# One-hots in a ring of six, three banks for sums and three for projections, a gather ring of six, in the forward stage of a two-layer graph kernel

## The chip, the cores and the metric

The kernel runs on one core of one Trainium2 chip. The metric is the device time in microseconds (us), as the median of three runs. The core has five engines that run their own instruction streams and meet through semaphores: PE (TensorE, matmuls), DVE (VectorE), ACT (ScalarE), POOL (GpSimd, which here issues the gathers) and SP (SyncE, which here issues the plain transfers). Matmul results land in PSUM, which has eight banks of 512 float32 columns for each of the 128 partitions. DVE and ACT can read them there.

## The reference

Two graph layers run over 3125 nodes with 256 features and 100000 edges, sorted by their destination node. The first layer is a gated message layer. The second has one weight matrix for each of 16 relations and for each direction, and it is the one that this change touches:

```python
def _typed_pass(feat, W, bias, src_idx, dst_idx, etypes, norm_per_edge, n):
    proj = jnp.einsum('ni,rio->rno', feat, W)
    m = proj[etypes, src_idx] + bias
    m = m * norm_per_edge[:, None]
    return segment_sum(m, dst_idx, num_segments=n)
...
m_forward = _typed_pass(feat, Wf, forward_bias, src, dst, etypes, norm_f, n)
m_backward = _typed_pass(feat, Wb, backward_bias, dst, src, etypes, norm_b, n)
s = feat @ loop_weight
return s + s + self_bias + m_forward + m_backward
```

## The kernel before

Edges are cut into 196 supertiles of 512 (four rows of 128). Nodes are cut into 25 blocks of 128. A segment sum over a supertile is four matmuls: a one-hot matrix, built by DVE by comparing destination numbers with the numbers of a block, times the four rows of messages. The sum is added by DVE to the accumulator `acc` of the block. Where a supertile reaches into further blocks, a further one-hot, four more matmuls and a further add follow for each of them.

The program has these stages, with their times in the profiled execution:

1. Node table and first layer, to 1432 us.
2. Forward projections, 1432 to 1750 us. PE multiplies the 25 blocks with the forward weights, two relations at a time. So there are 8 rounds q = 0 to 7 (the code and this text call a round a relation, though it holds two) of 25 projections. Each projection is six matmuls of 512 columns (`project`, L819) into one of five PSUM banks (`pslots`, number b % 5). ACT copies it to one of five staging buffers in SBUF (`evacuate`, L260), and SP stores it to memory (`store_projections`, L351). Semaphores: PE counts `s_proj`, ACT counts `s_pev[n]` and SP's transfers `s_pst[n]` for staging buffer n.
   - The first round runs together with the normalisation of the nodes in groups of five blocks (`node_group`, L607, on ACT; the loop at L1232 on DVE; the loop at L839 on PE). PE transposes the five blocks of a group and then projects them. In its `node_group(g)`, ACT normalises the blocks of group g-1, copies the high half of their transposes (`transposed_high`, L588) and evacuates the projections of group g-2.
   - At the start of every later round ACT first converts the weights of the next round (`weights_high`, L600). They come by a transfer that SP issues only after the last store of the round before (`relations`, L358). The evacuations of the round stand behind that in ACT's stream.
3. Forward stage, 1750 to 2794 us. POOL gathers the projected rows of each edge from memory, four indirect transfers for a supertile (L476), each followed by a small copy of the next indices (L455). The rows land in a ring of eight buffers (`gbuf`, RF = 8). A supertile's gather waits until the sum of supertile s-7 is done (L468). Meanwhile PE projects with the backward weights, one projection between two sums (L859 to L869). The sums alternate between the two banks of `pa`, the one-hots between two buffers, and DVE builds a one-hot one supertile ahead of the add (L1366, L1367). DVE also sorts the edges by source here, in pieces (`sort_region`).
4. Backward stage, from 2799 us: the same with the backward projections.

Nothing in this program is set by a planner. Each engine's order is the order in which its code is written.

Of the kernel before, what the change touches and what calls it, by code (L numbers as in the profile page):

```python
# [12 lines left out]
P = 128  # L13
# [5 lines left out]
J = 4  # L19
# [25 lines left out]
RF = 8  # L45
# [3 lines left out]
assert (ST - GS) % RS == 0 and (ST - GS) % (2 * RF) == 0 and 2 * QS % RF == 0  # L49


def gnn_program(nc, x, dst_l, src_l, typ_l, ea_t, W1, b1, W2, b2, Wg, bg, gamma, beta,
# [9 lines left out]
    with ctx:  # L62
# [6 lines left out]
        def sem(name):  # L69
# [21 lines left out]
        rows_b = sb("rows_b", [P, 4 * H])  # L91
        fbias_b, sbias_b = rows_b[:, 0:H], rows_b[:, H:2 * H]
# [35 lines left out]
                + [rows_a[:, :], ws[:, 1, :, :].bitcast(F32).rearrange("p c f -> p (c f)"), rows_b[:, :],  # L128
                   ws[:, 0, :, :].bitcast(F32).rearrange("p c f -> p (c f)")]]
# [33 lines left out]
        pslots = [pu[:, 0, :], pu[:, 1, :], pg[:, 0:2, :].rearrange("p j f -> p (j f)"),  # L163
                  pg[:, 2:4, :].rearrange("p j f -> p (j f)"), pc[:, 0:2, :].rearrange("p j f -> p (j f)")]
# [238 lines left out]
        def _(pool):  # L403
# [11 lines left out]

            for k in range(3):
# [84 lines left out]
        def _(act):  # L501
# [105 lines left out]
            def node_group(g):  # L607
# [33 lines left out]
        def _(pe):  # L641
# [84 lines left out]
            def products(k, bank, at, parts):  # L726

                keys = onehot if k else onehot0
                todo = [(j, rows) for rows in parts for j in range(J)]
                for n, (j, rows) in enumerate(todo):  # L730
                    _, _, width = rows.shape
                    last = nc.tensor.matmul(pa[:, bank, 0:width], keys[:, at, j, :], rows[:, j, :],  # L732
                                            start=(n == 0), stop=(n == len(todo) - 1))
                return last

            def sum_edges(k, s, par, rows, arrived, w):

                lo, hi, wx = w
                pe.wait_ge(s_oh[k], s + 1)
                pe.wait_ge(*arrived)  # L740
                if past(s, 2):
                    pe.wait_ge(s_add[k], s - 1)
                pe.wait_ge(s_xadd[k], wx + lo + 1)
                products(k, par, par, rows).then_inc(s_agg[k], 1)

            def sum_further(k, par, rows, w):

                lo, hi, wx = w
                with pe.If(hi > lo):
                    with pe.Fori(lo + 1, hi + 1) as b:  # L750
                        pe.wait_ge(s_xadd[k], wx + b)
                        pe.wait_ge(s_xoh[k], wx + b)
                        products(k, 1 - par, 2, rows).then_inc(s_xagg[k], 1)
# [4 lines left out]
            def sum_messages(s, par, w):  # L758
                sum_edges(0, s, par, counted(par), (s_mlo, s + 1), w)

            def sum_messages_further(par, w):
                sum_further(0, par, counted(par), w)

            def sum_projections(k, s, n, rnd, w):
                sum_edges(k, s, n % 2, [gbuf[n]], (s_gath[k][n], 16 * J * (rnd + 1)), w)
                sum_further(k, n % 2, [gbuf[n]], w)
# [52 lines left out]
            def project(q, u, b, d):  # L819

                n = b % 5
                if b >= 5 or past(q, 1):
                    pe.wait_ge(s_pev[n], 5 * q + b // 5)
                if d:
                    nc.tensor.matmul(pslots[n].rearrange("p (r f) -> p r f", r=2), ones_k[:, :],
                                     bias_k[:, 1:2, :].to_broadcast([P, 2, H]), start=True, stop=False)
                for m, (a, c) in enumerate(PARTS):
                    for kk in range(HK):
                        last = nc.tensor.matmul(pslots[n], hT[:, a, kk, b * P:(b + 1) * P], wsp[:, u, c, kk, :],  # L829
# [27 lines left out]
            for n, w in enumerate(windows_of(pe, 0, 0, GS)):  # L857
                sum_projections(1, n, n, 0, w)
# [593 lines left out]
```

## Time and profile before

| | us |
|---|---|
| median of 3 runs (lowest 3864.72, highest 3867.23) | 3866.43 |
| the profiled execution | 3863.81 |
| its span, first to last instruction | 3861.7 |

| engine | busy us | share of the span |
|---|---|---|
| PE | 3215.5 | 83% |
| DVE | 2459.4 | 64% |
| ACT | 993.2 | 26% |
| POOL | 2830.3 | 73% |

A busy share is an average over stages with different limits. So the stage has to be found first, and then the engine that never waits in it. Rows of a timeline give start, duration, engine, line, operation, names, and in brackets the idle time before the instruction and what ended it. Several equal instructions in a row are merged (x12), and their duration then runs from the first start to the last end. All times are from the start of the span.

### The profile page before, as it was taken

What the parts mean: (1) busy time and instruction counts of PE and PEld (TensorE: products, weight loads), DVE (VectorE), ACT (ScalarE), POOL (GpSimd) and SP (SyncE); (2) the same over time, 40 slices, a digit from 0 to 9 for tenths busy, and PEclk for the clock granted to TensorE, in tenths of its full rate; (3) what the DMA queues carried; (4) which work ended last, traced back from release to release, by engine and by line L of the source; (5) the groups of instructions that cost most, each with busy time, mean ns of one, the idle gap of its engine ahead of it and who ended that gap; (6) DMA issues with size and microseconds to landing.
All of it is one profiled execution on the core that took longest, in us unless ns stands there. A gap on an engine that the chain in (4) does not pass through costs nothing.

```text
span 3861.7 us, 76376 instructions
## 1 busy us (share of the span) xinstructions
PE 3215.5 (83%) x21136; PEld 2754.4 (71%) x21137; DVE 2459.4 (64%) x3368; ACT 993.2 (26%) x1538; POOL 2830.3 (73%) x4645
## 2 busy tenths in 40 slices
PE   5999999999999978998767777777766777777775
PEld 4999999999999977886555556566655656655554
DVE  6899999999999998886565652232253344433333
ACT  3555555555555544441111111111110000000000
POOL 2777777777777740007888888888788888888886
PEclk8999999999999999999999999999989999999999
DMA  5666656666665644664555565555533333333333
GB/s 167 174 176 175 177 173 176 174 174 172 173 172 171 172 118 143 209 208 149 158 151 157 157 149 166 156 157 152 150 97 99 99 99 99 99 99 99 99 99 111
DMA packets 322748, 569.93 MB, mean 148 GB/s; under 512 B 73896, under 2 KB 218392, under 8 KB 322584
## 3 DMA queue, kind: packets, MB, share of 16 engines
q0 software_dynamic: 137984, 411.19, 37.9%
q1 hardware_dynamic: 182732, 154.33, 12.4%
q10 hardware_dynamic: 1868, 2.52, 0.2%
q8 instruction: 67, 1.10, 0.1%
q14 instruction: 97, 0.79, 0.1%
HBM read 452.43 MB, written 115.41 MB: 147 GB/s over the span
## 4 chain that ended last, share of the span: by engine, by line
PE 41%; POOL 40%; issue 13%; DVE 1%; DMA 1%; POOLq 1%; ACT 1%; DVEq 0%; SPq 0%; ACTq 0%
POOL hr L491 18%; PE pc L722 14%; POOL fa L476 9%; PE pa L732 6%; PE pu L712 5%; POOL ws L476 4%; PE pg L696 4%; POOL gslot L455 3%; PE pu L704 3%; PE pu L829 3%; PE pg L829 3%; POOL rows_a L476 2%; POOL rows_b L476 2%; PE pc L829 1%; PE pc L684 1%
## 5 line engine op out<-in xcount | busy, mean ns | idle before, releaser
L436 POOL DMA_INDIRECT fa<-ptab,slot x784 | 775.0, 989 | 325.3 <-issue 252.5
L491 POOL DMA_INDIRECT hr<-proj,gslot x784 | 761.1, 971 | 129.7 <-issue 129.3
L476 POOL DMA_INDIRECT fa<-proj,gslot x400 | 388.2, 970 | 300.0 <-issue 299.6
L722 PE MATMUL pc<-ws,hr 128*128 128x256 f32 x4704 | 602.9, 284 | 0.0
L722 PEld LDWEIGHTS pc<-ws,hr 128*128 128x128 f32 x4704 | 569.2, 189 | 0.5 <-issue 0.5
L732 PE MATMUL pa<-fa,onehot 128*128 128x256 f32 x904 | 232.9, 405 | 137.3 <-issue 60.7
L1087 DVE TENSOR_TENSOR acc<-acc,pa 128x256 f32 x196 | 82.2, 419 | 404.4 <-PE pa L732 403.4
L774 PE MATMUL pu<-hr,fa 128*128 128x258 f32 x1056 | 247.4, 387 | 102.7 <-issue 58.6
L732 PEld LDWEIGHTS pa<-fa,onehot 128*128 128x128 f32 x904 | 171.7, 198 | 195.8 <-issue 173.8
L774 PE MATMUL pg<-hr,fa 128*128 128x258 f32 x1040 | 241.6, 384 | 82.7 <-issue 64.8
L1054 DVE SCALAR_TENSOR_TENSOR fa<-pc,base,src_f 128x1024 f32<-128x1024 f32 (+1 forms) x210 | 261.9, 1248 | 75.8 <-issue 66.9
L774 PE MATMUL pa<-hr,fa 128*128 128x258 f32 x1040 | 241.3, 384 | 79.9 <-issue 65.4
L774 PEld LDWEIGHTS pu<-hr,fa 128*128 128x128 f32 x1056 | 197.0, 191 | 151.6 <-issue 73.3
L569 ACT CAST hr<-fa 128x1024 fp32r<-128x1024 f32 x196 | 206.0, 1051 | 328.4 <-DVE fa L1061 328.4
L774 PEld LDWEIGHTS pg<-hr,fa 128*128 128x128 f32 x1040 | 192.8, 189 | 129.7 <-issue 80.9
L774 PEld LDWEIGHTS pa<-hr,fa 128*128 128x128 f32 x1040 | 192.9, 189 | 126.1 <-issue 81.1
L558 ACT ACTIVATE hr<-pu 128x512 fp32r<-128x512 f32 x392 | 213.1, 596 | 252.7 <-PE pu L712 252.7
L1061 DVE TENSOR_TENSOR fa<-fa,pc 128x1024 f32<-128x1024 f32 x196 | 239.4, 1221 | 58.1 <-PE pc L722 57.2
L1067 DVE TENSOR_TENSOR hr<-fa,hr 128x1024 fp32r<-128x1024 f32 x196 | 241.3, 1231 | 23.9 <-ACT hr L569 8.2
L732 PE MATMUL pa<-hr 128*128 128x258 f32 (+1 forms) x1760 | 247.0, 283 | 5.7 <-issue 3.6
L829 PE MATMUL pu<-hr 128*128 128x512 f32 x960 | 250.5, 405 | 0.6 <-ACT fa L268 0.6
L1038 DVE SCALAR_TENSOR_TENSOR hr<-pu,hr 128x1024 fp32r<-128x1024 f32 x196 | 238.2, 1215 | 4.6 <-ACT hr L558 4.6
(166 smaller groups left out, 5959.1 us busy)
## 6 DMA issues: line engine op xcount, KB each, us to landing
proj<-fa SPq DMA_DIRECT2D x400, 256.0 KB, 2.4
fa<-in_ea_t SPq DMA_DIRECT2D x196, 128.0 KB, 3.6
fa<-ptab,slot POOLq DMA_INDIRECT x784
hr<-proj,gslot POOLq DMA_INDIRECT x784, 2.8
fa<-in_Wrel SPq DMA_DIRECT2D x32, 256.0 KB, 3.1
ptab<-fa SPq DMA_DIRECT2D x25, 256.0 KB, 2.0
fa<-proj,gslot POOLq DMA_INDIRECT x400
ws<-proj,gslot POOLq DMA_INDIRECT x192
```

What stands on the lines that cost most here:

```text
L436: pool.indirect_dma_start(pbuf[:, n % 2, j, :], None, ptab[:, :], bass.IndirectOffsetOnAxis(ap=slot[:, n, j:j + 1], axis=0)).then_inc(s_ga ...
L476: pool.indirect_dma_start(gbuf[n][:, j, :], None, proj[0][:, :], bass.IndirectOffsetOnAxis(ap=gslot[:, at, j:j + 1], axis=0)).then_inc(s_g ...
L491: pool.indirect_dma_start(raw2[:, n, j, 0:H], None, proj[1][:, :], bass.IndirectOffsetOnAxis(ap=gslot2[:, n, j:j + 1], axis=0)).then_inc(s ...
L558: last = nc.scalar.activation(uT[:, par, 0, h, :, :].rearrange("p k e -> p (k e)"), pu[:, h, :], ACT.Relu)
L722: last = nc.tensor.matmul(pc[:, j, :], uT[:, par, a, j // 2, kk, j % 2 * P:(j % 2 + 1) * P], w2s[:, c, kk, :], start=False, stop=(j == jj ...
L732: last = nc.tensor.matmul(pa[:, bank, 0:width], keys[:, at, j, :], rows[:, j, :], start=(n == 0), stop=(n == len(todo) - 1))
L774: last = nc.tensor.matmul(out[:, 0:AW], keys[:, j, :], raw2[:, n, j, :], start=(j == 0), stop=(j == J - 1))
L829: last = nc.tensor.matmul(pslots[n], hT[:, a, kk, b * P:(b + 1) * P], wsp[:, u, c, kk, :], start=(not d and m == 0 and kk == 0), stop=(m = ...
L1038: nc.vector.scalar_tensor_tensor(out=uT[:, par, 1, :, :, :].rearrange("p h k e -> p h (k e)"), in0=pu[:, :, :], scalar=0.0, in1=uT[:, par, ...
L1054: return nc.vector.scalar_tensor_tensor(out=out, in0=numbers.unsqueeze(1).to_broadcast([P, J, width]), scalar=base[:, bass.ds(b, 1)], in1= ...
L1061: nc.vector.tensor_tensor(gate[:, par, :, :], gate[:, par, :, :], pc[:, :, :], ALU.mult).then_inc(s_msg, 1)
L1067: nc.vector.tensor_tensor(msg[:, par, 1, :, :], gate[:, par, :, :], msg[:, par, 0, :, :], ALU.subtract).then_inc(s_mlo, 1)
```

## The change

In the forward stage:

- One-hots lie in a ring of six buffers (`onehot1`: three in `onehot`, one in the new `onehot_f`, two in `rows_a`). DVE builds the one-hot of supertile s four supertiles ahead of its add (`compare1`, `add1`).
- Sums rotate over three banks (`sums1`: both of `pa`, and the second bank of `pg`). Further sums have a bank of their own (`further_sums`).
- Projections rotate over three banks instead of five (`pslots`, number b % 3), in the forward stage and in the forward projections before it, because both use `project` and `evacuate`. A projection waits for the evacuation of the one three before it. The five staging buffers stay.
- The gather ring has six buffers instead of eight. A gather of supertile s waits until the sum of supertile s-5 is done.
- In `node_group` ACT evacuates projection n of the older group right after normalising block n, one place earlier.

```diff
-RF = 8
+RF = 6
+FB = 3
...
-        pslots = [pu[:, 0, :], pu[:, 1, :], pg[:, 0:2, :].rearrange("p j f -> p (j f)"),
-                  pg[:, 2:4, :].rearrange("p j f -> p (j f)"), pc[:, 0:2, :].rearrange("p j f -> p (j f)")]
+        pslots = [pu[:, 0, :], pu[:, 1, :], pg[:, 0:2, :].rearrange("p j f -> p (j f)")]
+        sums1 = [pa[:, 0, 0:H], pa[:, 1, 0:H], pg[:, 2, :]]
...
-            copy(pstage[n].rearrange("p r f -> p (r f)"), pslots[n]).then_inc(s_pev[n], 1)
+            copy(pstage[n].rearrange("p r f -> p (r f)"), pslots[b % 3]).then_inc(s_pev[n], 1)
...
+            pool.sem_inc(s_add[1], 1)
+            pool.sem_inc(s_agg[1], 2)
...
-            pool.wait_ge(s_sb, 1)
             for s, n, rnd, at in sixteens(pool):
                 if past(s, RF):
-                    pool.wait_ge(s_agg[1], s - RF + 2)
+                    pool.wait_ge(s_agg[1], s - RF + 4)
...
-                    if g >= 2 and n >= 1:
-                        evacuate(act, nc.scalar.copy, 0, group(g - 2)[n - 1])
+                    if g >= 2 and n < GB:
+                        evacuate(act, nc.scalar.copy, 0, group(g - 2)[n])
...
+            def sum_projections(s, n, rnd, w):
+
+                lo, hi, wx = w
+                pe.wait_ge(s_oh[1], s + 1)
+                pe.wait_ge(s_gath[1][n], 16 * J * (rnd + 1))
+                if past(s, FB):
+                    pe.wait_ge(s_add[1], s - FB + 2)
+                products(sums1[n % FB], onehot1[n], [gbuf[n]]).then_inc(s_agg[1], 1)
...
             def project(q, u, b, d):
 
-                n = b % 5
-                if b >= 5 or past(q, 1):
-                    pe.wait_ge(s_pev[n], 5 * q + b // 5)
+                if b >= 3:
+                    pe.wait_ge(s_pev[(b - 3) % 5], 5 * q + (b - 3) // 5 + 1)
+                elif past(q, 1):
+                    pe.wait_ge(s_pev[(4, 2, 3)[b]], 5 * q)
...
+            def compare1(s, n, w):
+
+                lo, hi, wx = w
+                if past(s, GS):
+                    dve.wait_ge(s_agg[1], s - RF + 3)
+                match_nodes(onehot1[n], iota_p[:, 0:P], lo, s, dst_f).then_inc(s_oh[1], 1)
...
-                        one_hot(1, s, m % 2, dst_f, w[m % GS + 1])
-                        add_sums(1, s - 1, 1 - m % 2, dst_f, H, w[m % GS])
+                        compare1(s, (GS + QS * u + m) % RF, w[m % GS + GS])
+                        add1(2 * QS * i + QS * u + m, (QS * u + m) % RF, w[m % GS])
```

(`s_add[1]` and `s_agg[1]` start one and two higher now, so the counts in the waits read one and two more than what is meant.)

Two places show how the rows move. The first is PE's stream where the last group of blocks is projected and the second round of the forward projections begins. A projection is six matmuls; `pu` holds two banks, `pg` and `pc` are two more tensors of PSUM. Before:

```order
L648 MATMUL pa<-ident,acc 128x128 x2
L829 MATMUL pu<-hr 128x512 x12
L829 MATMUL pg<-hr 128x512 x12
L829 MATMUL pc<-hr 128x512 x6
L829 MATMUL pu<-hr 128x512 x12
L829 MATMUL pg<-hr 128x512 x12
L829 MATMUL pc<-hr 128x512 x6
```

Now:

```order
L653 MATMUL pa<-ident,acc 128x128 x2
L838 MATMUL pg<-hr 128x512 x6
L838 MATMUL pu<-hr 128x512 x12
L838 MATMUL pg<-hr 128x512 x6
L838 MATMUL pu<-hr 128x512 x18
L838 MATMUL pg<-hr 128x512 x6
L838 MATMUL pu<-hr 128x512 x12
```

The same projections go through three banks instead of five. In the row of 18 matmuls the last projection of one round and the first of the next stand in the same bank, one right after the other (b = 24 and b = 0, both b % 3 = 0).

The second place is ACT's stream in the node group with g = 3. L511 (now L516) normalises a block, L268 (now L272) evacuates a projection, L590 (now L595) copies the high half of a transpose. Before:

```order
L504 ACTIVATE rstd<-mv,eps_t 128x5 x2
L511 ACTIVATE acc<-res,nmr,rstd 128x256 x2
L268 COPY fa<-pu 128x512
L590 CAST hr<-pa 128x2x128
L511 ACTIVATE acc<-res,nmr,rstd 128x256
L268 COPY fa<-pu 128x512
L590 CAST hr<-pc 128x2x128
```

Now:

```order
L509 ACTIVATE rstd<-mv,eps_t 128x5 x2
L516 ACTIVATE acc<-res,nmr,rstd 128x256
L272 COPY fa<-pg 128x512
L516 ACTIVATE acc<-res,nmr,rstd 128x256
L272 COPY fa<-pu 128x512
L595 CAST hr<-pa 128x2x128
L516 ACTIVATE acc<-res,nmr,rstd 128x256
```

Two evacuations instead of one now stand ahead of the first copy of a transpose.

## Rows read from the trace of the kernel before

**Rows 1.** The page, chain of work that ended last, by engine.

```profile
PE 41%; POOL 40%; issue 13%; DVE 1%; DMA 1%; POOLq 1%; ACT 1%; DVEq 0%; SPq 0%; ACTq 0%
```

**Rows 2.** Stages: window, length, busy PE, PEld, DVE, ACT, POOL, clock, DMA, GB/s.

```profile
1512.00:1746.00 234.00, 233.40 (x1026) 191.75 (x1025) 205.57 (x301) 105.70 (x181) 4.48 (x1) 1.00 0.62 207
1774.00:2794.00 1020.00, 767.48 (x3149) 600.46 (x3150) 455.73 (x752) 122.32 (x205) 891.84 (x1505) 0.97 0.55 155
```

**Rows 3.** Line 476: ns min/median/max, starts of the first and last, idle before.

```profile
L476 POOL DMA_INDIRECT fa<-proj,gslot x400: 942/972/982, 1750.5 to 2792.9; - x134
...
  PE pa L732: 0.5, 2
```

**Rows 4.** Timeline, POOL, one gather behind its copy.

```profile
2505.03 0.97 POOL L476 DMA_INDIRECT ws<-proj,gslot  x1 [0.15 <-issue]
```

**Rows 5.** Timeline, POOL, the last gather of the stage, the first of the next.

```profile
2792.88 0.94 POOL L476 DMA_INDIRECT fa<-proj,gslot  x1 [0.30 <-issue]
...
2799.22 0.99 POOL L491 DMA_INDIRECT hr<-proj,gslot  x1 [3.80 <-issue]
```

**Rows 6.** Timeline, add of supertile 1 and first gather of supertile 6.

```profile
1780.61 0.42 DVE L1087 TENSOR_TENSOR acc<-acc,pa 128x256 f32 x1 [0.73 <-PE pa L732]
...
1784.20 0.97 POOL L476 DMA_INDIRECT rows_b<-proj,gslot  x1 [0.15 <-issue]
```

**Rows 7.** Timeline, forward projections, round 1 to round 2.

```profile
1540.63 2.88 PE L829 MATMUL pu<-hr 128*128 128x512 f32 x12
1540.83 0.59 ACT L268 COPY fa<-pc 128x512 f32<-128x512 f32 x1 [0.77 <-PE pc L829]
1542.15 1.99 SPq L348 DMA_DIRECT2D fa<-in_Wrel  x2
...
1546.62 1.05 ACT L604 CAST hr<-fa 128x1024 fp32r<-128x1024 f32 x1 [5.20 <-DMA fa<-in_Wrel]
1547.57 1.06 ACT L268 COPY fa<-pu 128x512 f32<-128x512 f32 x2
...
1548.20 0.98 PE L829 MATMUL pu<-hr 128*128 128x512 f32 x3 [0.60 <-ACT fa L268]
```

**Rows 8.** Groups of ACT, 1512 to 1746 us: busy, mean ns, idle before.

```profile
L604 ACT CAST hr<-fa 128x1024 fp32r<-128x1024 f32 x7 | 7.4, 1052 | 31.8 <-DMA fa<-in_Wrel 31.8
```

**Rows 9.** Timeline, node group with g = 4.

```profile
1480.71 1.09 ACT L511 ACTIVATE acc<-res,nmr,rstd 128x256 f32<-128x256 f32 x2
...
1483.51 0.37 ACT L590 CAST hr<-pa 128x256 fp32r<-128x256 f32 x1 [1.24 <-PE pa L648]
...
1487.95 0.43 ACT L590 CAST hr<-pa 128x256 fp32r<-128x256 f32 x1
```

**Rows 10.** Timeline, ACT, first normalisation and first copy, g = 2, 3, 5.

```profile
1455.85 1.10 ACT L511 ACTIVATE acc<-res,nmr,rstd 128x256 f32<-128x256 f32 x2
...
1459.40 0.37 ACT L590 CAST hr<-pc 128x256 fp32r<-128x256 f32 x1 [1.99 <-PE pc L648]
...
1469.32 1.10 ACT L511 ACTIVATE acc<-res,nmr,rstd 128x256 f32<-128x256 f32 x2
...
1470.78 0.37 ACT L590 CAST hr<-pa 128x256 fp32r<-128x256 f32 x1
...
1491.82 1.09 ACT L511 ACTIVATE acc<-res,nmr,rstd 128x256 f32<-128x256 f32 x2 [0.46 <-DVE nmr L901]
...
1494.44 0.37 ACT L590 CAST hr<-pc 128x256 fp32r<-128x256 f32 x1 [1.06 <-PE pc L648]
```

**Rows 11.** Timeline, PE after an idle stretch of the forward stage.

```profile
2293.85 0.62 PE L825 MATMUL pu<-bias_k,ones_k 128*128 128x512 f32 x1 [5.01 <-issue]
...
2294.27 2.76 PE L829 MATMUL pu<-hr 128*128 128x512 f32 x6
```

**Rows 12.** Timeline, POOL and DVE where a weight split runs.

```profile
2044.70 1.22 DVE L1213 TENSOR_TENSOR hr<-fa,hr 128x1024 fp32r<-128x1024 f32 x1
2044.77 1.19 POOL L455 COPY gslot<-row_src 128x1 int32 x1
```

More of the change, by code:

```diff
@@ L127, in gnn_program @@
                 [fa[:, n * J * H:(n + 1) * J * H] for n in range(GS)]
-                + [rows_a[:, :], ws[:, 1, :, :].bitcast(F32).rearrange("p c f -> p (c f)"), rows_b[:, :],
-                   ws[:, 0, :, :].bitcast(F32).rearrange("p c f -> p (c f)")]]
+                + [ws[:, n, :, :].bitcast(F32).rearrange("p c f -> p (c f)") for n in (1, 0)]]
+        onehot1 = [onehot[:, n, :, :] for n in range(3)] + [onehot_f[:, :, :]] + [
+            rows_a[:, n * SE:(n + 1) * SE].rearrange("p (j n) -> p j n", j=J) for n in range(2)]
+        further_onehot1 = src_t[:, 0:SE].bitcast(F32).rearrange("p (j n) -> p j n", j=J)
         pstage = [fa[:, 4224 + n * 512:4736 + n * 512].rearrange("p (r f) -> p r f", r=2) for n in range(5)]
@@ L724, in core, with products @@
                 last.then_inc(s_core, 1)
-            def products(k, bank, at, parts):
-                keys = onehot if k else onehot0
+            def products(out, keys, parts):
                 todo = [(j, rows) for rows in parts for j in range(J)]
@@ L731, in products, with counted, sum_messages, sum_messages_further @@
                     _, _, width = rows.shape
-                    last = nc.tensor.matmul(pa[:, bank, 0:width], keys[:, at, j, :], rows[:, j, :],
+                    last = nc.tensor.matmul(out[:, 0:width], keys[:, j, :], rows[:, j, :],
                                             start=(n == 0), stop=(n == len(todo) - 1))
                 return last
-            def sum_edges(k, s, par, rows, arrived, w):
+            def counted(par):
+                return [msg_all[:, par, 0, :, :], msg[:, par, 1, :, :]]
+            def sum_messages(s, par, w):
                 lo, hi, wx = w
-                pe.wait_ge(s_oh[k], s + 1)
-                pe.wait_ge(*arrived)
+                pe.wait_ge(s_oh[0], s + 1)
+                pe.wait_ge(s_mlo, s + 1)
                 if past(s, 2):
[L742 to L746, printed above, removed]
+                    pe.wait_ge(s_add[0], s - 1)
+                pe.wait_ge(s_xadd[0], wx + lo + 1)
+                products(pa[:, par, :], onehot0[:, par, :, :], counted(par)).then_inc(s_agg[0], 1)
+            def sum_messages_further(par, w):
                 lo, hi, wx = w
@@ L828, in project @@
                     for kk in range(HK):
-                        last = nc.tensor.matmul(pslots[n], hT[:, a, kk, b * P:(b + 1) * P], wsp[:, u, c, kk, :],
+                        last = nc.tensor.matmul(pslots[b % 3], hT[:, a, kk, b * P:(b + 1) * P], wsp[:, u, c, kk, :],
                                                 start=(not d and m == 0 and kk == 0), stop=(m == 2 and kk == HK - 1))
@@ L1348, in _ @@
             dve.wait_ge(s_selfadd, NB)
-            w = windows_of(dve, 0, 0, GS)
-            one_hot(1, 0, 0, dst_f, w[0])
-            for n in range(1, GS):
-                one_hot(1, n, n % 2, dst_f, w[n])
-                add_sums(1, n - 1, 1 - n % 2, dst_f, H, w[n - 1])
+            for n, w in enumerate(windows_of(dve, 0, 0, GS)):
+                compare1(n, n, w)
             with dve.Fori(0, NQ // 4) as i:
@@ L1372, in _ @@
                                 weights_low(q + 1, 0)
-            w = windows_of(dve, 0, ST - 1, 1)[0]
+            w = windows_of(dve, 0, ST - GS, GS)
+            for n in range(GS - 1):
+                add1(ST - GS + n, (ST - GS + n) % RF, w[n])
+            w = w[-1]
             windows(1)
@@ L1379, in _ @@
                 compare2(n, n, w2)
[L1380 removed]
+            add1(ST - 1, (ST - 1) % RF, w)
             dve.wait_ge(s_xadd[1], w[2] + w[1] + 1)
[L1382 removed]
+            dve.wait_ge(s_add[1], ST + 1)
             for b in range(NB):
```

86 lines of the change are left out of this document (41 added, 45 removed).

## The prediction

> **What bounds the kernel now.** I first read the chain of work that ended last [rows 1]. PE and POOL share it almost evenly, 41% and 40%, so there are stages that PE sets and stages that POOL sets. The table by stretches tells them apart. From 1512 to 1746 us, the forward projections, PE is busy 233.40 of 234 us [rows 2]. From 1774 to 2794 us, the forward stage, PE is busy 767.48 of 1020 us [rows 2]. The view of the gather line shows POOL in that stage: the first gather starts at 1750.5 and the last at 2792.9, and POOL idled for PE only 0.5 us in all, in 2 places [rows 3]. The median gather is 0.972 us, and the idle time ahead of it is 0.15 us behind its index copy [rows 4]. So 784 gathers follow each other at (2792.9 - 1750.5) / 783 = 1.331 us, 5.3 us for a supertile, and nothing that PE or DVE do in the forward stage shortens it. The change is named for the forward stage, yet it also takes two of five banks from the projections before it, and those stand on the path.
>
> **The forward stage: one-hots ahead, three banks for sums.** Its gathers stay 784, its copies come to 8 more: the ring's last turn needs none, and that turn has six supertiles instead of eight. A gather without a copy takes 0.94 + 0.30 us [rows 5], one with a copy 1.331, so 8 x 0.09 = +0.7 us. PE's waits for one-hots and DVE's waits for sums get shorter, and both lie beside the gathers: worth 0. POOL's wait for `s_sb` goes; it stood behind the wait for the last store, and DVE sets it ahead of all its sorting, so that is 0 too. The start of the stage hangs on the last store of the forward projections, its end on the last gather and, through the last projection, its evacuation and its store, on the first gather of the next stage, 2799.22 [rows 5]. In PE's order the last projection still stands behind the sum of supertile 194, and that sum behind the gather, so the end moves with the gathers.
>
> What the stage could gain: where DVE splits weights beside it, a POOL copy took 1.19 us instead of 0.19 [rows 12]. At most 8 of those, so 8 us. The splits stay in their places between the gathers, so I take 0.
>
> **The ring of six.** POOL's gather of s now waits for the sum of s-5 instead of s-7. I compared, for all supertiles from 6 on, the start of the gather of s with the add that follows the sum of s-5. The smallest distance is at s = 6: add at 1780.61, gather at 1784.20, so 3.6 us are left [rows 6]. Only if PE falls behind by more does POOL stop. With one-hots four ahead, PE falls behind less. The projections can hold it up: three banks and five staging buffers are eight projections without a store, ten before. I take 0; the other end is below, as a rival.
>
> **The forward projections, between two rounds.** This is the large term. At each of 7 round starts ACT waits for weights before it evacuates anything: 31.8 us over 7, or 4.54 us each [rows 8]. Five banks cover that. In the rows at 1540 us [rows 7] PE starts the new round at 1540.63, without a pause behind the old one. ACT evacuates the last projection of the old round until 1540.83 + 0.59 = 1541.42, waits 5.20 us for the weights, casts at 1546.62, and the first of two evacuations (1547.57, 1.06 us for both) ends at about 1548.10. PE goes on at 1548.20, after an idle time of 0.60 us.
>
> With three banks two waits arise:
> - The first projection of a round (b = 0) goes to the bank of the last (b = 24). It waits from 1540.63 until that evacuation ends and 0.1 us of release have passed, 1541.52: 0.89 us. Behind it in PE's stream stands the whole round.
> - Three projections take 3 x 1.365 us (233.40 / 1026 x 6 from [rows 2]), to 1545.61. The fourth needs the evacuation of the first, which still ends at 1548.10. PE starts at 1548.20: 2.59 us.
>
> At the mean wait of 4.54 us, which is 0.66 less than the 5.20 here, the second is 1.93 us. A round start costs 0.89 + 1.93 = 2.8 us, 7 of them 19.7 us, less the 0.60 us that is lost now: **+19.1 us**. Inside a round the evacuation ends 0.9 us behind its projection and is needed only two projections (2.73 us) behind it, so it costs nothing. The ends of this term: 0, if the weights came ahead of need, and 19.7 + 7 x 1.4 = 29 us, if the clock drops each time (below).
>
> The Trainium skill ("Perfetto Trace Analysis", section Matmuls) asks that matmul groups rotate through different banks, so that an evacuation overlaps the next group. By that rule three banks do as well as five, except where b = 24 and b = 0 meet, and the sum would be 7 x 0.89 = 6 us. The rows of the round start speak against it, since there ACT is held for 5 us, longer than three projections. The row decides; the rule's result is a rival.
>
> **The first round, in groups of blocks.** PE projects the five blocks of a group and then transposes the next five. Now its fourth and fifth projection (b >= 3) need the evacuations of the group's first and second, and these stand in ACT's next node group, behind the normalisation. So PE's next transposes, ACT's copies of them and DVE's part wait for that. From ACT's first normalisation at T: it ends at T + 0.55, the evacuation at T + 1.1, the fourth projection runs until T + 2.6, the fifth until T + 4.0 (its evacuation is done by T + 2.3), and transposing until the first copy takes 0.4: T + 4.4. Before, the first copy came at T + 3.55, 1.46 and 2.62 [rows 10] and 2.80 [rows 9], so +0.85, +2.94, +1.78 and +1.60, 7.2 us in all. The last copy of a group no longer has an evacuation ahead of it. Before, the five copies took 1483.51 to 1487.95, 4.44 us [rows 9]; now I expect 4.1. That returns 0.3 each, 1.3 in all: **+5.9 us**. DVE's statistics come behind the last copy, so nothing covers it. Ends: 0, and 5.9 + 4 x 2 x 1.365 = 17 us, if these projections run at the lower clock.
>
> **The sum.** 19.1 + 5.9 + 0.7 = 25.7 us. The profiled execution took 3863.81 us, so 3889.5. The median of the runs lies 2.6 us above the profiled one, so I forecast **3892 us**.
>
> **The rivals.**
> - *The clock falls as well.* After an idle time of 5.01 us, six matmuls took 2.76 us [rows 11] where twelve take 2.88 [rows 7]; that is 1.2 GHz instead of 2.4 for those six, 1.4 us lost. If that happened at 7 round starts and 4 groups, 11 x 1.4 = 15 us: 3907. Against it: the new idle times are 0.9 and 1.9 us. The stage with such gaps between all sums ran at a granted clock of 0.97 [rows 2]. The Trainium skill ("TensorE: Matmul & The Clock Gate", Part 1) states the halved clock behind idle time, and the row agrees. 12%.
> - *POOL starves on six buffers.* At the start of each of the four loop turns PE pauses, 5.01 us in the row [rows 11]. If the ring's slack were used up there, by projections that wait for stores, each turn could cost 5 us: +20 on top, 3912. Speaks for it: 3.6 us at s = 6. Against: POOL waited 0.5 us in all with eight. It decides once a sum of s-5 ends behind the start of gather s. 9%.
> - *Rotation is enough.* Only b = 24 against b = 0 is felt, and the groups are hidden: 6.2 + 0.7 us, 3873. The wait of 4.54 us speaks against it. 7%.
> - *Nothing is felt*, as the change's waits all lie beside other work: 3867. 3%.
> - *The other side: faster.* POOL is relieved. With one-hots built elsewhere in time, its copies no longer meet DVE's splits, 8 x 1.0 us [rows 12], and the projections are covered: 3858. It needs both the term of +19.1 and that of +5.9 to be nothing. 4%.
>
> The forecast has 65%. The range of 3876 to 3905 leaves out the last three rivals below, most of the other two above, and is meant to hold 8 in 10. About 0.2%, 7.7 us, is what can be told from no change. Faster by more: 4%. Within: rotation and nothing felt, 7 + 3 = 10%. Slower: 65 + 12 + 9 = 86%.
>
> **What the profile after should show.** Between 1500 and 1780 us, round starts (ACT's weight casts) 25 x 1.365 + 2.8 = 36.9 us apart instead of 34.1, each with PE idle for 0.9 us and for about 2 us, released by ACT's evacuation; the granted clock in that stretch stays near 1.00. The first gather of the forward stage at 1750.5 + 25 = 1775.5 us. From there to the last gather 1043 us, POOL waiting for PE under 1 us, DVE and PE with less idle time between sums that shortens nothing. Fewer ACT waits for store transfers behind the weights, because only three evacuations pile up. The backward stage as before. I am wrong if the first gather starts before 1765, or if the gathers take more than 1050 or less than 1037 us.

## The result, and the profile after

| | before | after |
|---|---|---|
| median, us (lowest to highest, runs) | 3866.51 (3864.43 to 3867.34, 8) | 3890.26 (3888.14 to 3895.02, 8) |
| the profiled execution, us | 3863.81 | 3890.14 |
| its span, us | 3861.7 | 3888.3 |

The changed kernel is slower by 23.8 us: the ratio is 1.0064, with a 95% interval of 1.0053 to 1.0075. The forecast was 3892 us, in a range of 3876 to 3905.

The page of the kernel after first: the span, the busy time and share of each engine with its number of instructions, and the chain of work that ended last.

```profile
span 3888.3 us, 76064 instructions
...
PE 3234.2 (83%) x21136; PEld 2763.7 (71%) x21137; DVE 2457.4 (63%) x3368; ACT 994.9 (26%) x1538; POOL 2830.1 (73%) x4653
...
PE 41%; POOL 38%; issue 14%; DVE 2%; DMA 2%; ACT 1%; POOLq 1%; DVEq 0%; SPq 0%; ACTq 0%
```

The busy times hardly differ, and a reader who compared only shares would find nothing. The chain has the same two owners as [rows 1]. So, as before, the stages have to be compared one by one. The table by stretches of the kernel after (window, length, busy PE, PEld, DVE, ACT, POOL, granted clock, DMA share, GB/s):

```profile
1518.00:1775.00 257.00, 239.92 (x1047) 194.43 (x1045) 211.56 (x310) 107.96 (x182) 4.74 (x1) 1.00 0.55 191
1800.00:2820.00 1020.00, 773.46 (x3139) 605.84 (x3137) 450.31 (x746) 122.00 (x205) 893.03 (x1513) 0.96 0.55 155
```

In the forward projections PE was busy 233.40 of 234 us [rows 2]. Now it is busy 239.92 of 257 us, at the full clock of 1.00. In the forward stage nothing has changed that POOL would feel: 893.03 us busy of 1020, where [rows 2] has 891.84. The gather line after (ns min/median/max, first and last start), with the only idle time of it that PE ended, and the first gather of the next stage:

```profile
L481 POOL DMA_INDIRECT fa<-proj,gslot x528: 942/972/1248, 1776.3 to 2818.7; - x176
L481 POOL DMA_INDIRECT ws<-proj,gslot x256: 942/972/1935, 1799.3 to 2798.7; - x128
...
  PE pa L736: 0.2, 1
```

```profile
2824.52 0.99 POOL L496 DMA_INDIRECT hr<-proj,gslot  x1 [3.24 <-issue]
```

The first gather has moved from 1750.5 to 1776.3, by 25.8 us. The gathers take 2818.7 - 1776.3 = 1042.4 us, exactly what they took [rows 3]. The next stage begins at 2824.52 instead of 2799.22 [rows 5], 25.3 us later. From there to the end of the span there are 1063.8 us, 1062.5 before. The two spans differ by 26.6 us. So nearly all of the loss, 25.8 us, arises before the first gather, in the part of the program that the change is not named for.

ACT's weight casts divide that part. They start at these times (L604 before, L609 after):

| | first | second | third | fourth | tenth, last of the stage |
|---|---|---|---|---|---|
| before | 1434.56 | 1499.14 | 1511.71 | 1546.62 | 1751.42 |
| after | 1435.04 | 1505.41 | 1518.46 | 1556.29 | 1777.22 |

From the first to the second lie the node groups with the first round: 64.58 us before, 70.37 after, +5.8. From the third to the tenth are seven rounds: 239.71 before, 258.76 after, +19.1, or 2.7 each. A round took 34.1 us and now takes 36.8. The remaining +0.9 is spread over the start and the gap between the second and third cast. The whole is 25.8, the delay of the first gather.

The round start in the kernel after, PE, ACT and SP (start, duration, engine, operation, in brackets the idle time ahead and what ended it):

```profile
1586.56 1.52 PE L838 MATMUL pu<-hr 128*128 128x512 f32 x6
...
1588.12 0.58 ACT L272 COPY fa<-pu 128x512 f32<-128x512 f32 x1 [0.77 <-PE pu L838]
...
1588.76 3.02 PE L838 MATMUL pu<-hr 128*128 128x512 f32 x12 [0.68 <-ACT fa L272]
...
1589.50 0.97 SPq L352 DMA_DIRECT2D fa<-in_Wrel  x2
...
1591.62 1.52 PE L838 MATMUL pg<-hr 128*128 128x512 f32 x6
...
1593.09 1.04 ACT L609 CAST hr<-fa 128x1024 fp32r<-128x1024 f32 x1 [4.38 <-DMA fa<-in_Wrel]
...
1594.04 1.06 ACT L272 COPY fa<-pu 128x512 f32<-128x512 f32 x2
```

```profile
1594.67 3.06 PE L838 MATMUL pu<-hr 128*128 128x512 f32 x12 [1.53 <-ACT fa L272]
```

Read from the top. The last projection of a round (1586.56) is evacuated at 1588.12, and the first of the next waits 0.68 us for that. Three projections follow at once. Meanwhile ACT sits 4.38 us for its weights. It casts them, and only then evacuates. The fourth projection waits 1.53 us for the first of these copies. It waits 1.45 to 1.66 us at six of the seven round starts, and 2.53 us at one, where ACT waited 5.37 us for its weights. With five banks the longest wait of ACT, 5.20 us, cost PE 0.60 us [rows 7], and the six others, 4.4 us on average, cost it nothing.

### The profile page after: what moved, and what is told of

The parts are those of the page before. It is cut to its first block, busy times and chain, and to the rows that moved or that the text cites. A ratio compares the mean times of both kernels' runs of the same rounds, so it can differ in the third digit from the quotient of the medians.

```text
span 3888.3 us, 76064 instructions
## 1 busy us (share of the span) xinstructions
PE 3234.2 (83%) x21136; PEld 2763.7 (71%) x21137; DVE 2457.4 (63%) x3368; ACT 994.9 (26%) x1538; POOL 2830.1 (73%) x4653
## 4 chain that ended last, share of the span: by engine, by line
PE 41%; POOL 38%; issue 14%; DVE 2%; DMA 2%; ACT 1%; POOLq 1%; DVEq 0%; SPq 0%; ACTq 0%
POOL hr L496 18%; PE pc L727 13%; POOL fa L481 10%; PE pa L736 6%; POOL ws L481 6%; PE pu L838 5%; PE pu L717 5%; PE pg L701 4%; PE pu L709 3%; POOL gslot L461 3%; PE pg L838 2%; PE pc L689 1%; DMA fa<-ptab,slot 1%; POOL fa L442 1%; DMA fa<-proj,gslot 0%
## 5 line engine op out<-in xcount | busy, mean ns | idle before, releaser
L481 POOL DMA_INDIRECT fa<-proj,gslot x528 | 512.9, 971 | 339.3 <-issue 339.2
L838 PE MATMUL pu<-hr 128*128 128x512 f32 x1632 | 421.9, 401 | 18.7 <-ACT fa L272 18.7
L838 PEld LDWEIGHTS pu<-hr 128*128 128x128 f32 x1632 | 315.6, 194 | 93.4 <-ACT fa L272 21.3
L272 ACT COPY fa<-pu 128x512 f32<-128x512 f32 x272 | 158.2, 586 | 664.9 <-PE pu L838 664.8
L481 POOL DMA_INDIRECT ws<-proj,gslot x256 | 249.4, 974 | 40.7 <-issue 40.4
```

Source lines behind the costliest of these rows:

```text
L481: pool.indirect_dma_start(gbuf[n][:, j, :], None, proj[0][:, :], bass.IndirectOffsetOnAxis(ap=gslot[:, at, j:j + 1], axis=0)).then_inc(s_g ...
L838: last = nc.tensor.matmul(pslots[b % 3], hT[:, a, kk, b * P:(b + 1) * P], wsp[:, u, c, kk, :], start=(not d and m == 0 and kk == 0), stop= ...
```

## The experiments

All comparisons are with the kernel before, run on the same chip between the others; its median was 3864.95 to 3865.67 us there, and 3866.51 when the changed kernel was timed. The kernels with other bank numbers give `project` and `evacuate` a function `at(b)`, the bank of projection b, apart for the first round, the other forward rounds and the forward stage. In these PE also waits for all evacuations once, ahead of the forward stage. In the tables the ratios are of medians, and the other columns are from the one profiled execution of each kernel.

### Is it the banks in the projections?

`five_fwd`: the kernel after, with five banks for all forward projections. The forward stage keeps all of the change.

```diff
-        pslots = [pu[:, 0, :], pu[:, 1, :], pg[:, 0:2, :].rearrange("p j f -> p (j f)")]
+        pslots = [pu[:, 0, :], pu[:, 1, :], pg[:, 0:2, :].rearrange("p j f -> p (j f)"),
+                  pg[:, 2:4, :].rearrange("p j f -> p (j f)"), pc[:, 0:2, :].rearrange("p j f -> p (j f)")]
+        FIRST, FORWARD, BACKWARD = five, five, three
```

> The changed kernel with five PSUM banks for the forward projections (rounds 0 to 7, up to 1776 us), and three only in the forward stage; PE waits once for all evacuations before the stage. Theory (the loss is all in the forward projections, where three banks don't cover ACT's wait for weights and the group order): first gather back at about 1751 us, gathers still 1043 us, time 3867 us (3865 to 3869), the 0.7 us for eight more copies remaining. Rival (the ring of six, the sums' banks or the one-hots in the forward stage cost): first gather at 1751, but gathers or the tail longer, time 3872 or more.

`before_three`: the kernel before, with three banks and ACT's earlier evacuations. Its forward stage is otherwise the old one.

```diff
-            copy(pstage[n].rearrange("p r f -> p (r f)"), pslots[n]).then_inc(s_pev[n], 1)
+            copy(pstage[n].rearrange("p r f -> p (r f)"), pslots[b % 3]).then_inc(s_pev[n], 1)
...
-                    if g >= 2 and n >= 1:
-                        evacuate(act, nc.scalar.copy, 0, group(g - 2)[n - 1])
+                    if g >= 2 and n < GB:
+                        evacuate(act, nc.scalar.copy, 0, group(g - 2)[n])
```

> The kernel before with one part of the change alone: projections rotate over three banks, and ACT's evacuations in the node groups come one place earlier. Ring of eight, two banks for sums and one-hots one ahead stay. Theory: all of the loss is here, first gather at 1776 us, 3889 to 3890 us. Rival (the forward stage's part of the change hides a further loss or gives something back): 3885 or less, or 3895 or more.

`four_fwd` (four banks in the forward projections) and `five_first` (five in the first round alone) grade it:

```diff
+        FIRST, FORWARD, BACKWARD = four, four, three
```

> The changed kernel with four banks in all forward projections. Theory (PE resumes when ACT has evacuated the first projection of the round, some 6.9 us behind the end of the round before; each bank covers one projection, 1.365 us): a round start costs 1.4 us instead of 2.7, spacing 35.5 us, 7 x 1.3 = 9 us less; in the groups only the fifth projection waits, 4 to 5 us less; 3877 us. Rival (a fixed price for any reuse of a bank within a round): as with three banks, 3890 us.

```diff
+        FIRST, FORWARD, BACKWARD = five, three, three
```

> The changed kernel with five banks in the first round of the forward projections alone (the one that runs in groups with the normalisation), three from the second round on. Theory (the fourth and fifth projection of a group wait for evacuations of the next node group, and PE's transposes stand behind them): the groups take 64.6 us between the weight casts at their two ends, as before the change, instead of 70.4; round starts stay 36.8 us apart; 3884 us. Rival (the groups' loss comes from ACT's moved evacuations, which this kernel keeps, and not from the banks): 70 us between the casts, 3890 us.

| kernel | median us (runs) | ratio to before [95%] | node groups us | round us | first gather |
|---|---|---|---|---|---|
| before | | | 64.6 | 34.1 | 1750.5 |
| after | 3890.26 (8) | 1.0064 [1.0053, 1.0075] | 70.4 | 36.8 | 1776.3 |
| `before_three` | 3890.56 (5) | 1.0064 [1.0050, 1.0078] | 71.9 | 36.9 | 1779.2 |
| `five_first` | 3882.53 (5) | 1.0045 [1.0031, 1.0059] | 65.3 | 37.2 | 1770.7 |
| `four_fwd` | 3873.96 (10) | 1.0022 [1.0012, 1.0031] | 64.9 | 35.5 | 1760.2 |
| `five_fwd` | 3863.08 (11) | 0.9996 [0.9987, 1.0005] | 64.5 | 34.2 | 1748.0 |

(Node groups: first to second weight cast. Round: mean of the six from the fourth cast to the tenth.)

Taking the banks away from the old kernel makes all of the loss, and giving them back removes all of it. `before_three` has none of the change in the forward stage and lies at 3890.56 us, where the kernel after lies. `five_first` takes back the node groups alone, 70.4 to 65.3 us, and its first gather is 5.6 us earlier than in the kernel after. Four banks return the groups and half of the round starts. What they leave stands in the round start of `four_fwd`:

```profile
1579.59 3.02 PE L844 MATMUL pu<-hr 128*128 128x512 f32 x12 [0.68 <-ACT fa L276]
...
1583.99 1.05 ACT L613 CAST hr<-fa 128x1024 fp32r<-128x1024 f32 x1 [4.45 <-PE pg L844]
...
1585.57 3.01 PE L844 MATMUL pu<-hr 128*128 128x512 f32 x12 [0.25 <-ACT fa L276]
```

ACT is held as long, 4.45 us, but PE's second idle time is 0.25 us instead of 1.53: one bank covers one projection more, about 1.36 us. And the gathers of `five_fwd`, whose forward stage is that of the change, take 2792.0 - 1748.0 = 1044 us, so the stage itself gives and takes nothing:

```profile
L485 POOL DMA_INDIRECT fa<-proj,gslot x528: 942/972/1253, 1748.0 to 2792.0; - x176
```

One of the rounds of `five_first` took 38.6 us, while its neighbours took 36.8 to 37.3. Its PE row behind ACT's hold, and that of the round after it:

```profile
1660.92 4.44 PE L844 MATMUL pu<-hr 128*128 128x512 f32 x12 [2.00 <-ACT fa L276]
...
1699.51 3.06 PE L844 MATMUL pu<-hr 128*128 128x512 f32 x12 [1.68 <-ACT fa L276]
```

PE was idle 0.32 us longer, and twelve matmuls took 4.44 us instead of 3.06. The window over them shows the granted clock at 0.66:

```profile
1661.00:1666.00 5.00, 5.00 (x15) 3.96 (x16) 4.56 (x7) 2.01 (x4) 0.00 (x0) 0.66 0.61 210
```

The profiled execution of `five_first` took 3886.23 us, 3.7 us more than its median, so other executions of it may not have this. The next experiment shows the same at most of its round starts.

The node groups show it too. `before_three` takes 71.9 us for them and the kernel after 70.4. The group with g = 3 of `before_three`, with the window over its last two rows:

```profile
1467.30 2.88 PE L829 MATMUL pu<-hr 128*128 128x512 f32 x12
1472.93 2.08 PE L829 MATMUL pg<-hr 128*128 128x512 f32 x6 [2.75 <-ACT fa L267]
1474.81 2.69 PE L829 MATMUL pu<-hr 128*128 128x512 f32 x6
...
1473.00:1478.00 5.00, 4.94 (x16) 3.64 (x16) 2.92 (x8) 1.00 (x3) 0.00 (x0) 0.66 0.32 107
```

In the kernel after, the matmuls ahead of this wait ran at a granted clock of 0.72 (1464 to 1470 us), so PE came later and waited 1.12 us instead of 2.75, and the two projections behind the wait ran at 1.00 and took 1.60 and 1.53 us instead of 2.08 and 2.69. `early_w`, below, has the kernel after's node groups and took 71.8 us for them, with 2.72 us of idle time there and a granted clock of 0.67 behind it. The profiled executions of `before_three` and `early_w` lie 3.7 and 3.3 us above their medians. So the length of the node groups depends by 1.5 us on where the clock is low, and the same code can show either.

### Which of the two waits of a round start costs?

The prediction had two: b = 0 behind b = 24 in one bank, and the fourth projection behind ACT's hold. `turn24` takes the first away: b = 24 goes to bank 1, from the second round on.

```diff
+        turned24 = lambda b: 1 if b == NB - 1 else b % 3
+        FIRST, FORWARD, BACKWARD = three, turned24, turned24
```

> The changed kernel; only the last projection of a round (b = 24) goes to bank 1 instead of bank 0 in rounds 1 to 15, so that it doesn't share a bank with the first of the next. The prediction counted this as 0.89 us at each of 7 round starts. If the two waits simply add: 7 x 0.89 = 6.2 us less, 3884 us. Theory (PE resumes when ACT has got the weights and evacuated the first projection, whatever it waited for before, so that the first wait is hidden in the second): no change, 3890 us, the round starts still 36.8 us apart.

`early_w` takes the second away: SP issues the next weights ahead of the store of b = 12, not behind that of b = 24. `early_w_turn24` does both.

```diff
+                    if b == 12 and not last:
+                        sp.wait_ge(s_wlo, q + 1)
+                        load_weights(q + 2, u)
```

> The changed kernel; SP issues the weights of round q+2 in the middle of round q (before the store of b = 12) instead of after its last store. Theory (ACT's wait for weights is what holds the banks): ACT's casts wait no more, round starts 34.1 + 0.9 = 35.0 us apart instead of 36.8, 7 x 1.8 = 12 us less: 3878 us; the wait at b = 24 against b = 0 stays. Rival (three banks are too few in themselves, whatever ACT waits for): round starts stay at 36.8, 3890 us.

> Both: early weights, and b = 24 in bank 1. Theory: now the wait of 0.89 us shows, since nothing hides it: round starts 34.1 us apart, 7 x 2.65 = 18.6 us less than the changed kernel, 3872 us, of which the node groups hold the last 6 us. If the two waits simply added, this and the run with early weights alone would differ by 6.2 us too, and the run with b = 24 alone as well.

| kernel | median us (runs) | ratio to before [95%] | round us | first gather |
|---|---|---|---|---|
| after | 3890.26 (8) | 1.0064 [1.0053, 1.0075] | 36.8 | 1776.3 |
| `turn24` | 3899.06 (5) | 1.0082 [1.0068, 1.0096] | 38.35 | 1783.2 |
| `early_w` | 3871.75 (11) | 1.0018 [1.0009, 1.0027] | 35.0 | 1761.2 |
| `early_w_turn24` | 3867.35 (11) | 1.0005 [0.9996, 1.0014] | 34.0 | 1753.3 |

`turn24` went the wrong way, against every expectation. Its round start:

```profile
1625.93 4.24 PE L844 MATMUL pu<-hr 128*128 128x512 f32 x18
...
1630.01 1.52 PE L844 MATMUL pg<-hr 128*128 128x512 f32 x6
...
1632.46 1.04 ACT L613 CAST hr<-fa 128x1024 fp32r<-128x1024 f32 x1 [4.38 <-DMA fa<-in_Wrel]
...
1633.41 1.07 ACT L276 COPY fa<-pu 128x512 f32<-128x512 f32 x2
...
1634.04 4.60 PE L844 MATMUL pu<-hr 128*128 128x512 f32 x12 [2.51 <-ACT fa L276]
```

The first wait is gone: 18 matmuls run through. But PE goes on only at 1634.04, which is 1.58 us behind ACT's cast. In the kernel after it goes on at 1594.67, also 1.58 us behind the cast. ACT's hold sets that point, so the 0.68 us only moved into the second wait. And twelve matmuls behind the single stretch of 2.51 us took 4.60 us, where they took 3.06 behind 0.68 and 1.53 us. The windows of these matmuls, `turn24` and then the kernel after:

```profile
1634.00:1639.00 5.00, 4.96 (x15) 3.92 (x16) 4.22 (x7) 1.87 (x4) 0.00 (x0) 0.66 0.62 211
```

```profile
1594.00:1600.00 6.00, 5.33 (x23) 4.41 (x24) 5.27 (x8) 3.35 (x7) 0.00 (x0) 1.00 0.61 211
```

The granted clock is 0.66 in the one and 1.00 in the other. The same happened behind the single stretches of 3.93, 2.70, 2.47 and 2.57 us of `turn24`. The sixth of its starts kept the clock:

```profile
1710.67 3.02 PE L844 MATMUL pu<-hr 128*128 128x512 f32 x12 [2.47 <-ACT fa L276]
```

That round took 36.9 us, what a round takes in the kernel after, and the five others took 38.3 to 39.6. So the slower matmuls make the difference, and taking away the first wait is worth nothing at the same clock, as the theory in the expectation said. One of the five runs of `turn24` took 3890.44 us, the time of the kernel after; whether its clock stayed up is not shown. This is the clock rival of the prediction. The length of the idle time alone does not decide it, because the kernel after has such a stretch as well, behind one of 0.68 us, and kept its clock:

```profile
1557.87 3.01 PE L838 MATMUL pu<-hr 128*128 128x512 f32 x12 [2.53 <-ACT fa L272]
```

In `early_w` the cast does not hold ACT any more, and only the first wait is left:

```profile
1582.40 0.59 ACT L272 COPY fa<-pu 128x512 f32<-128x512 f32 x1 [0.77 <-PE pu L838]
1582.89 1.05 ACT L609 CAST hr<-fa 128x1024 fp32r<-128x1024 f32 x1
1583.04 3.02 PE L838 MATMUL pu<-hr 128*128 128x512 f32 x12 [0.68 <-ACT fa L272]
```

Its rounds take 35.0 us. With b = 24 turned they take 34.0, those of five banks, and there the turn is worth what it promised. So three banks are enough in the rounds as long as ACT is not held and b = 24 and b = 0 do not meet. These two kernels still have the longer node groups (71.8 and 70.4 us). That their first gathers lie only 10.7 and 2.8 us behind that of before is helped by a start of the stage that was 2.1 and 2.8 us earlier (first cast 1432.43 and 1431.79). The first casts of all kernels here lie between 1430.6 and 1436.5 us. What shifts them was not looked into, so a median that moves by 2 us is no evidence for an edit.

### What does the forward stage wait for, and what is the change worth there?

If POOL's issue of gathers sets the stage, fewer instructions on POOL must shorten it, and the same for old and new sums. Each gather is followed by a copy of one column of indices. `before_onecopy2` (from the kernel before) and `five_onecopy2` (from `five_fwd`) copy the four columns of a supertile at once, in the forward and the backward stage.

```diff
-                    if not ends(s, RF):
-                        copy_index(gslot, (at + RF) % (2 * RF), j, row_src, s + RF, s_rows)
+                    if not ends(s, RF) and j == 0:
+                        copy_indices(gslot, (at + RF) % (2 * RF), row_src, s + RF, s_rows)
```

> The kernel before; POOL copies the four index columns of a supertile in one copy behind the first gather, instead of one column behind each of the four gathers, in the forward and the backward stage. Theory (POOL's issue paces both stages: 1.33 us for a gather with a copy, 1.25 without): 3 x 0.075 x 188 = 42 us less in each stage, the forward gathers take 1001 us instead of 1043, time 3780 us. Rival (the gathers are paced by the transfers or by the sums on PE and DVE, and POOL's copies lie beside that): no change, 3865 us, with POOL waiting longer for PE.

> The changed kernel with five banks in the forward projections and POOL's one copy for four index columns in the forward and backward stage. Theory (POOL paces the forward stage even at 5.1 us for a supertile, so the deeper one-hots and the third bank for sums are worth nothing): the same as the kernel before with the one copy, 3782 us within 4 us. Rival (with POOL faster, PE's waits for one-hots and DVE's sorting come to the surface in the kernel before, and the change takes them away): 5 us or more less, 3777 or below.

Measured: `before_onecopy2` 3781.98 us (5 runs), ratio 0.9786 [0.9772, 0.9799]; `five_onecopy2` 3782.46 us (5 runs), ratio 0.9783 [0.9770, 0.9797]. The gather lines of `before_onecopy2`, forward and backward, and two supertiles' worth of its timeline:

```profile
L480 POOL DMA_INDIRECT fa<-proj,gslot x400: 942/946/981, 1749.2 to 2748.4; - x134
```

```profile
L495 POOL DMA_INDIRECT hr<-proj,gslot x784: 942/946/5608, 2754.9 to 3754.5; - x196
```

```profile
2301.39 0.94 POOL L480 DMA_INDIRECT rows_a<-proj,gslot  x1 [0.30 <-issue]
2302.33 0.20 POOL L461 COPY gslot<-row_src 128x4 int32 x1
...
2302.70 0.97 POOL L480 DMA_INDIRECT rows_a<-proj,gslot  x1 [0.16 <-issue]
...
2303.97 0.95 POOL L480 DMA_INDIRECT rows_a<-proj,gslot  x1 [0.30 <-issue]
```

A copy of four columns takes 0.20 us, as one column's does. Three of four gathers now follow the last at 1.24 to 1.27 us instead of 1.33. The forward gathers take 999 us instead of 1042, the backward ones 1000 instead of 1037 (2799.2 to 3836.4 before). That is 81 of the 84 us. Both kernels come to the same time, so the new ring of one-hots and the third bank for sums bring nothing even at this pace.

So how fast must the gathers be before they do? `before_half` and `five_half` issue two of the four gathers of a supertile in the forward stage and use each gathered row twice, so half of the gathered rows are left out. `before_half` starts from the kernel before, `five_half` from `five_fwd`. Here POOL waits for the sums.

```diff
-                for j in range(J):
+                for j in range(J // 2):
```

> The kernel before; in the forward stage only two of the four gathers of a supertile are made (and two index copies), and the four matmuls of a sum use the two rows twice. It leaves out half of the gathered rows. POOL then needs 2.7 us for a supertile instead of 5.3. Theory (behind POOL stand PE, with a projection of about 1.8 us and a sum of 1.7 us, and DVE's one-hots and sorting of about 3.8 us in the first half of the stage, one waiting for the other): the forward stage takes 4.2 to 4.8 us for a supertile, 820 to 940 us instead of 1043. Rival (PE or DVE are as slow as POOL, 5.3 us): 1043 us still.

> The changed kernel with five banks in the forward projections and the same half of the gathers. Theory (the change's forward part is sound, and was only covered by POOL): PE goes nearly without waits, 3.7 to 4.0 us for a supertile, 730 to 790 us for the stage, at least 60 us less than the kernel before with half of the gathers. Rival (one-hots ahead and three banks do nothing even where PE and DVE are the bound): the same time within 10 us.

The gather line, the idle time that PE ended, and the stage's window (columns as above), of `before_half`:

```profile
L476 POOL DMA_INDIRECT fa<-proj,gslot x200: 942/972/1898, 1749.2 to 2582.5; - x100
...
  PE pa L732: 277.8, 113
...
1750.00:2583.00 833.00, 726.34 (x3190) 603.49 (x3191) 459.80 (x767) 120.63 (x201) 458.52 (x768) 0.97 0.45 130
```

Of `five_half`:

```profile
L485 POOL DMA_INDIRECT fa<-proj,gslot x264: 942/972/1140, 1745.8 to 2554.5; - x132
...
  PE pa L740: 188.2, 105
  PE pg L740: 102.3, 61
...
1746.00:2555.00 809.00, 736.31 (x3228) 617.36 (x3229) 463.36 (x775) 120.73 (x203) 454.29 (x772) 0.96 0.46 134
```

`before_half` took 3676.64 us (4 runs), `five_half` 3636.84 us (4 runs). POOL waits for PE in both, 278 and 291 us, in `five_half` for sums in the banks of `pa` and of `pg`. With half of the gathers the change is worth 39.8 us. In the profiled executions, which lie 36.5 us apart, 32.7 us are between the first gather and the first of the next stage (859.9 and 827.2 us). What went is a part of PE's wait for one-hots. In the window of `before_half` it waits 94.4 us for them. In that of `five_half` it waits 1.9 us for one-hots of the ring, and 47.9 us for those of further sums, which the ring does not hold. The stage of `before_half` is as long as was expected (820 to 940 us). For the change the direction was as expected and the size was not: at least 60 us had been expected. In `five_half` PE is busy 91% of the time (736.31 of 809), so little was left to gain. The sums of the old kernel need 833 us for 196 supertiles, 4.3 us each, and the gathers 5.3. The change speeds up what was a whole microsecond per supertile faster than its supplier.

## Why the prediction was right

By its own steps:

- **POOL sets the forward stage.** Right. 1042.4 us of gathers before and after; fewer copies shorten the stage, a faster PE side does not.
- **The forward stage is worth +0.7 us** for eight missing copies. Measured 0.0. The difference is less than what can be read.
- **The ring of six.** Right. POOL waited 0.2 us for PE, once. The prediction's measure, from the add behind the sum of s-5 to the gather of s, is smallest at s = 153 after, 4.2 us. The prediction had 3.6 us at s = 6 from the rows of before [rows 6], and at s = 153 the kernel before has 5.7 us. That place lies behind a pause of PE's (9.54 us at 2580.15), as the rival feared, and the distance there did shrink:

```profile
2589.61 0.42 DVE L1105 TENSOR_TENSOR acc<-acc,pa 128x256 f32 x1 [3.76 <-PE pa L736]
...
2593.80 0.97 POOL L481 DMA_INDIRECT fa<-proj,gslot  x1 [0.15 <-issue]
```
- **Seven round starts, +19.1 us.** Measured +19.1 from the third to the tenth cast, and the forecast spacing of 36.9 us came out at 36.8. The idle times, forecast as 0.9 and about 2 us, are 0.68 and 1.53 us in the round shown. Another 0.3 us is in the matmuls right behind them: twelve take 3.02 and 3.06 us instead of 2.88. Over the seven starts PE idled 16.6 us, where 19.7 had been forecast, and the matmuls behind the waits lost about 2 us that the forecast had at nothing. The two misses go against each other, so that the sum is this close is in part luck.
- **What was wrong in that step** is its reading as two prices. The prediction put 0.89 us on b = 24 and b = 0 in one bank and 1.93 us on ACT's hold. The sum holds because the prediction had worked out the second from a fixed point, the end of ACT's first copy. That point takes the first wait in, and so `turn24`, which removed it, saved nothing. Only without the hold is it a price of its own, 1.0 us a round (`early_w` against `early_w_turn24`).
- **The first round in groups, +5.9 us.** Measured +5.8, with some luck: where the clock is low at another place of the same groups, in `before_three` and `early_w`, they are 1.5 us longer. From the first normalisation of a group to the first copy the forecast was 4.4 us; measured 4.47, 4.44, 4.48 and 4.48. One group in the kernel after:

```profile
1470.28 0.60 ACT L516 ACTIVATE acc<-res,nmr,rstd 128x256 f32<-128x256 f32 x1
...
1470.78 0.56 ACT L272 COPY fa<-pg 128x512 f32<-128x512 f32 x1
...
1471.49 1.60 PE L838 MATMUL pg<-hr 128*128 128x512 f32 x6 [1.12 <-ACT fa L272]
...
1472.93 1.53 PE L838 MATMUL pu<-hr 128*128 128x512 f32 x6
...
1474.72 0.37 ACT L595 CAST hr<-pa 128x256 fp32r<-128x256 f32 x1 [2.39 <-PE pa L653]
```

  The fourth projection starts when the copy of the first is through, the fifth follows, and ACT waits 2.39 us for the transposes behind them, as worked out.
- **The clock rival (12%).** At the round starts it didn't occur: 1.00 in the stretch of the forward projections. In the node groups the clock is below 1.00 in both kernels, 0.82 before (1434 to 1499 us) and 0.79 after (1435 to 1505 us). The reason given, idle times of 0.9 and 1.9 us, carries less than it seemed. One start of the kernel after had 2.53 us and kept 1.00; `turn24` lost the clock behind 2.47 us once and kept it behind 2.47 us once, and `five_first` lost it once behind 2.00 us. What decides between such starts stays open.
- **Rotation is enough (7%).** The rule of the Trainium skill ("Perfetto Trace Analysis", section Matmuls), that rotating banks lets an evacuation overlap the next group, holds in `early_w_turn24`: three banks, rounds of 34.0 us. It isn't enough in the changed kernel, since the evacuating engine is held for 4.38 us and a cast on top, longer than three banks last.
- **The first gather** was forecast for 1775.5 us and started at 1776.3. ACT's waits for store transfers in the forward projections, 6.6 us before, are gone, as forecast.

The sum was 25.7 us on the profiled execution, which took 26.3 us more. The forecast of the median is 1.7 us high, because the median of before was added at its distance of 2.6 us, and the profiled execution of after lies 0.1 us from its median.

## What to carry to other kernels

A bank count is enough only if banks times the length of a matmul group cover the longest time until the evacuating engine gives back the first bank, not the mean time of an evacuation. Here that time is 6.6 us once a round, from the end of the last projection of the old round (1588.08) to where PE goes on (1594.67). Five banks cover 6.8 us, four 5.5 and three 4.1, and the rounds of 34.2, 35.5 and 36.8 us follow that. A change made for one stage through a helper that another stage shares has to be priced in both, and it is worth something only where its stage waits for the engines it relieves: look for the engine that never waits (here POOL), and count the instructions in its loop first. That was worth 84 us, three index copies fewer per supertile, where the reordering of sums was worth nothing.

## What the runs showed of the hardware

- Idle stretches of PE of 2 to 4 us may or may not be followed by a lower granted clock. In `turn24` single stretches of 3.93, 2.70, 2.57, 2.51 and 2.47 us were, with 0.66 behind that of 2.51 and twelve matmuls in 4.60 us instead of 3.06, and another of 2.47 us was not (3.02 us). Of the starts with two waits, 0.68 us and a longer one with three projections between, the seven of the kernel after (up to 2.53 us) kept the clock, and one of `five_first` (2.00 us) did not (twelve matmuls in 4.44 us). So a stretch of this length is a risk and not a price. Merging the two waits into one made the kernel slower by 8.8 us between the medians of `turn24` and after, but one run of the five took as long as the kernel after.
- An index copy of four columns on POOL takes as long as one of one column (0.20 us). A gather behind a copy starts 1.33 us after the gather before it, one without a copy 1.24 to 1.27 us, since between two gathers POOL idles 0.30 us and behind a copy only 0.15. So a copy in the loop costs about 0.07 us of POOL's time and not its own length. It adds up to the 81 us of the two stages only because there are six copies fewer per supertile in them, 188 times (752 copies in each stage before, 188 in `before_onecopy2`).
